# Queries, keys and values projected ahead of the attention loop, shifted copies stacked through memory

## The diff under test

Queries, keys and values of all batches are projected once in the prelude, four batches to a matmul for queries and keys, into `qflat`, `kflat` and `vv`; x is normalised earlier for that. The weights' columns are reordered, so that head h is feature row h modulo 16. Three shifted copies of the keys are stored to memory (`kd`) and loaded back into the block-diagonal tile `kbd`, whose zeros are set once. The taps are applied to the queries instead of the keys, by nine VectorE operations a batch two batches ahead; the result goes through memory (`qd`) into `qs`. The contraction of the score matmul has 128 rows, 24 of each 32 in use. Values shifted by one token are one transfer for all batches. The taps' softmax is computed on 128 partitions with the taps replicated by the weight matrix. `xnT` takes the place of half of the second expert weights, whose first loads move into the loop. The branch for other masks is adapted too.

```diff
+        def sp_causal(sp):
+            def keys(b, u):
+                sp.wait_ge(st_kd[b // 4], 16 * SHIFT3)
+                for hh in range(GHEADS):
+                    rows = slice(32 * hh, 32 * hh + SHIFT3 * HD)
+                    src = kd[b].rearrange("k (d n) t -> (k d) (n t)", n=H)[:, hh * HG * T:(hh + 1) * HG * T]
+                    sp.dma_start(kbd[u][rows, hh].rearrange("p g t -> p (g t)"), src).then_inc(ld_qk[u], 16)
+
+            def put_queries(b):
+                sp.wait_ge(s["c_qt"], 3 * b + 3)
+                sp.dma_start(qd[b].rearrange("k p t -> p k t"), qtap).then_inc(s["st_qd"], 16)
+
+            def queries(b, u):
+                sp.wait_ge(s["st_qd"], 16 * (b + 1))
+                for hh in range(GHEADS):
+                    rows = slice(32 * hh, 32 * hh + SHIFT3 * HD)
+                    src = qd[b].rearrange("k (d n) t -> (k d) (n t)", n=H)[:, hh * HG * T:(hh + 1) * HG * T]
+                    sp.dma_start(qs[u][rows].rearrange("p g t -> p (g t)"), src).then_inc(ld_qk[u], 16)
+
+            for b in range(2):
+                keys(b, b)
+            for b in range(2):
+                put_queries(b)
+                queries(b, b)
+            sp.wait_ge(s["v_sb"], B // 4)
+            sp.dma_start(v1[1:128].rearrange("p b h d -> p (b h d)"), vv[0:127].rearrange("p b h d -> p (b h d)")).then_inc(s["ld_v1"], 16)
+            for b in range(B):
+                if b + 2 < B:
+                    put_queries(b + 2)
+                    sp.wait_ge(s["c_conv"], (b + 1) * HG)
+                    keys(b + 2, b % 2)
+                    queries(b + 2, b % 2)
+                if b < GE // 2:
+                    load_w2(sp, GE // 2 + b)
...
+            for j in range(B // 4):
+                sp.wait_ge(s["qkT_sb"], 2 * j + 2)
+                if j == 0:
+                    sp.wait_ge(s["pads"], 2)
+                for k in range(SHIFT3):
+                    src = kflat[:, 4 * j * ROW + k:4 * (j + 1) * ROW + k].rearrange("p (b t) -> p b t", t=ROW)[:, :, 0:T]
+                    sp.dma_start(kd[4 * j:4 * j + 4, k].rearrange("b p t -> p b t"), src).then_inc(st_kd[j], 16)
...
             def products(b):
-                pool.wait_ge(s["c_act"], b * 5 + 1)
+                wait(pool, s["c_bandps"], b)
                 pool.tensor_tensor(bandw[:, 0:(BAND + 1) * BW].rearrange("p (n h) -> p n h", h=H),
                                    headmask[:].rearrange("p (o h) -> p o h", o=1).broadcast_to([128, 2 * BAND + 2, H]),
                                    Kband[:, b, :].rearrange("p (n o) -> p n o", o=1).broadcast_to([128, 2 * BAND + 2, H]), ALU.mult)
                 for lag in range(4):
-                    ins = pool.tensor_tensor(prod[:, lag, 1 + lag:T + 1], qk[:, 0, lag:], qk[:, 1, 0:T - lag], ALU.mult)
+                    ins = pool.tensor_tensor(prod[:, lag, 1 + lag:T + 1], qflat[:, b * ROW + 1 + lag:(b + 1) * ROW],
+                                             kflat[:, b * ROW + 1:(b + 1) * ROW - lag], ALU.mult)
                 ins.then_inc(s["c_prod"], 1)
-
-            def spread_keys(b, u, half):
...
-                for g in range(2 * half, 2 * half + 2):
-                    kg1 = ktap[:, g, :].rearrange("p (o t) -> p o t", o=1).broadcast_to([AROWS, GHEADS, T])
-                    ins = pool.tensor_tensor(kbd[u][:, g], kg1, gm, ALU.mult)
-                ins.then_inc(s["c_kbd"], 1)
...
+            pool.wait_ge(s["ehcopy"], B + QUAD)
+            pool.wait_ge(s["seq_pe"], 1)
+            pool.memset(qflat[:, 0:B * ROW + 4:ROW], 0.0)
+            pool.memset(kflat[:, 0:B * ROW + 4:ROW], 0.0).then_inc(s["pads"], 1)
+            pool.memset(vv[:, :, :, HD:HD + 1], 1.0).then_inc(s["pads"], 1)
+            pool.memset(v1[0:1], 0.0)
+            pool.memset(flat[:, FREE:FREE + 1024], 0.0)
+            pool.memset(prod[:], 0.0)
+            pool.memset(bandw[:, (BAND + 1) * BW:], 0.0)
+            pool.wait_ge(s["seq_pe"], 3)
+            pool.memset(eh_all[:], 0.0).then_inc(s["pads"], 1)
...
-            def plain(b, u):
-                act.activation(xb[u][:], xnT[:, b, :], ACT.Copy).then_inc(s["c_xb"], 1)
-                act.wait_ge(s["c_unit"], b * 7 + 1)
-                wait(act, s["c_prod"], b)
-                act.activation(qk.rearrange("p k t -> p (k t)"), bank[0][:, 0:2 * T], ACT.Copy).then_inc(s["c_act"], 1)
-
-            def queries(b, u, half):
-                act.wait_ge(s["c_unit"], b * 7 + 4 + half)
-                src = bank[1 - half][:, 0:2 * (T + 2)].rearrange("p (g t) -> p g t", g=2)
-                for r in range(3):
-                    ins = act.activation(qs[u][32 * r:32 * r + 32, 2 * half:2 * half + 2, :], src[32 * r:32 * r + 32, :, r:r + T],
-                                         ACT.Copy, scale=HD ** -0.5)
-                ins.then_inc(s["c_act"], 1)
...
+            def qk_copy(n):
+                dst, scale = ((qflat, HD ** -0.5), (kflat, 1.0))[n % 2]
+                j = n // 2
+                if n == 0:
+                    act.wait_ge(s["pads"], 1)
+                act.wait_ge(s["qkT_ps"], n + 1)
+                act.activation(dst[:, 4 * j * ROW:4 * (j + 1) * ROW].rearrange("p (b t) -> p b t", t=ROW)[:, :, 1:T + 1],
+                               bank[n % 4][:].rearrange("p (b t) -> p b t", b=4), ACT.Copy, scale=scale).then_inc(s["qkT_sb"], 1)
...
+        def v_copy(dve, j):
+            dve.wait_ge(s["v_ps"], j + 1)
+            if j == 0:
+                dve.wait_ge(s["pads"], 2)
+            dve.tensor_copy(vv[:, 4 * j:4 * j + 4, :, 0:HD], bank[4][:].rearrange("p (b h d) -> p b h d", b=4, d=HD)).then_inc(s["v_sb"], 1)
+
         def dve_causal(dve):
-
-            dve.tensor_copy(kernrep1.rearrange("b k (h d) -> b k h d", d=HD),
-                            kern[:].rearrange("b h (k o) -> b k h o", o=1).broadcast_to([B, TAPS, H, HD])).then_inc(s["kg_ready"], 1)
-            for hg in range(HG):
-                for k in range(3):
-                    taps3 = kern[:, hg * GHEADS:(hg + 1) * GHEADS, k::3].rearrange("b h (r o) -> b r h o", o=1)
-                    ins = dve.tensor_copy(kernrep[:, hg * 3 + k, :].rearrange("b (r h d) -> b r h d", r=3, d=HD),
-                                          taps3.broadcast_to([B, 3, GHEADS, HD]))
-            ins.then_inc(s["kg_ready"], 1)
-            dve.wait_ge(s["kg_ps"], 1)
+            def query_taps(b, r):
+                if r == 0:
+                    wait(dve, s["st_qd"], 16 * b)
+                    if b % 4 == 0:
+                        dve.wait_ge(s["qkT_sb"], b // 2 + 1)
+                else:
+                    dve.wait_ge(s["c_qt"], 3 * b + r)
+                for k in range(SHIFT3):
+                    src = qflat[:, b * ROW + r:b * ROW + r + T]
+                    w = taps9[:, 3 * r + k, b:b + 1]
+                    if r == 0:
+                        ins = dve.tensor_scalar(qtap[:, k, :], src, w, None, ALU.mult)
+                    else:
+                        ins = dve.scalar_tensor_tensor(qtap[:, k, :], src, w, qtap[:, k, :], ALU.mult, ALU.add)
+                ins.then_inc(s["c_qt"], 1)
+
+            for r in range(3):
+                query_taps(0, r)
             dve.memset(Kband[:, :, 2 * 8:2 * 8 + 2], 0.0)
             for n, (lag, al) in enumerate(BANDS):
                 for sub in range(2):
                     col, be = 2 * SLOT_OF[n] + sub, al - lag + sub
                     if -1 <= be <= 1:
                         tap_k = (al + 1) * 3 + be + 1
-                        ins = dve.tensor_scalar(Kband[:, :, col], bank[5][:, tap_k * B:(tap_k + 1) * B], HD ** -0.5, None, ALU.mult)
+                        ins = dve.tensor_copy(Kband[:, :, col], taps9[:, tap_k, :])
                     else:
                         ins = dve.memset(Kband[:, :, col], 0.0)
             ins.then_inc(s["kh_ready"], 1)
-            dve.wait_ge(s["kg_ps"], 2)
-            dve.tensor_copy(Kg.rearrange("p k b -> p (k b)"), bank[4][0:AROWS, 0:HG * 3 * B]).then_inc(s["kg_sb"], 1)
-            dve.wait_ge(s["kg_sb"], 1)
-
-            def keys(b, half):
...
-                        if k == 0:
-                            ins = dve.tensor_scalar(ktap[:, hg, :], src[:, g, 0:T], w, None, ALU.mult)
...
-                            ins = dve.scalar_tensor_tensor(ktap[:, hg, :], src[:, g, k:k + T], w, ktap[:, hg, :], ALU.mult, ALU.add)
...
-                ins.then_inc(s["c_dve"], 1)
+            for r in range(3):
+                query_taps(1, r)
+            for j in range(1, B // 4):
+                v_copy(dve, j)
...
-                if hg < 2 and there(b + 1, B):
-                    keys(b + 1, hg)
+                if hg < 3 and there(b + 2, B):
+                    query_taps(b + 2, hg)
...
+            dve.wait_ge(s["ld_x"], 32)
+            for b in range(B):
+                dve.bn_stats(stats[:, b + B, :], x[:, b, :])
+            deviations(D, B, 2 * B, lambda ins: ins.then_inc(s["x_var"], 1))
+
+            def normalise_x(lo, hi):
+                for b in range(lo, hi):
```

(189 more changed lines are left out.)

243 lines of the change are left out of this document (103 added, 140 removed).

## The computation

```python
# attention, on layernorm(x)
attn = einsum('bhqd,bhkd->bhqk', x@Wq, x@Wk) * hd**-0.5
eh = gelu(ln(ctx @ hist_W + hist_b)); aw = softmax(gelu(eh @ ctx_W1 + b) @ ctx_W2 + b, axis=1)
kp = gelu(ln(sum(eh * aw, 1) @ kg_W1 + b)) @ kg_W2 + kg_b2
kernels = softmax(kp.reshape(B, H, 9), -1)            # one 3 x 3 kernel per batch and head
attn = where(mask, 0, attn)                           # mask: future tokens
attn = conv3x3(attn, kernels)                         # padding 1
p = softmax(where(mask, -inf, attn), -1)
x = x + tanh(g_xattn) * ((p @ (x@Wv)) @ proj_W + proj_b)
# mixture of experts, on layernorm(x): top 2 of 32, capacity 154
x = x + tanh(g_ffn) * sum_k w_k * (gelu(xe @ w1 + b1) @ w2 + b2)
```

## Baseline

| | |
|---|---|
| time, median of 3 (range) | 457.02 us (455.1 to 458.69) |
| profiled execution: time, span | 458.65 us, 456.8 us |
| mean granted TensorE clock | 0.892 |
| busy: TensorE matmul, VectorE, ScalarE, GpSimd | 364.7, 292.9, 241.1, 240.3 us |
| first score matmul in the chain of waits | 80.39 us |

### Its profile

How to read it: one execution, slowest core, us unless ns; L and a number is a source line. 1 busy time by engine, 2 the same in 40 slices (tenths; PEclk the granted TensorE clock), 3 DMA queues, 4 the chain that set the end, 5 groups by cost and what they waited for, 6 DMA issues and landing times.

```text
span 456.8 us, 8476 instructions
## 1 busy us (share of the span) xinstructions
PE 364.7 (80%) x2443; PEld 306.3 (67%) x2468; DVE 292.9 (64%) x1010; ACT 241.1 (53%) x773; POOL 240.3 (53%) x390
## 2 busy tenths in 40 slices
PE   4388847999999999999999999951039988888920
PEld 3267336688888888888888888740028978777910
DVE  2993684666667788888988898764842323333326
ACT  1169153778787777778777787611004435334400
POOL 1043007765556755667756577231337777777730
PEclk9869865999999999999999999965557989999975
DMA  7579000000000000000001000001004868775136
GB/s 217 132 258 305 7 0 1 2 0 1 2 1 1 2 1 1 2 1 2 1 1 47 1 2 0 3 0 49 1 17 137 263 204 253 220 226 168 52 103 203
DMA packets 37898, 32.99 MB, mean 72 GB/s; under 512 B 5664, under 2 KB 30688, under 8 KB 37856
## 3 DMA queue, kind: packets, MB, share of 16 engines
q1 hardware_dynamic: 32912, 26.06, 18.6%
q0 software_dynamic: 2560, 5.25, 3.7%
q10 hardware_dynamic: 2384, 1.18, 0.9%
HBM read 25.66 MB, written 6.82 MB: 71 GB/s over the span
## 4 chain that ended last, share of the span: by engine, by line
PE 61%; DVE 15%; DMA 8%; POOL 6%; issue 6%; ACT 3%; DVEq 1%; SPq 0%; ACTq 0%; POOLq 0%
PE bank L1188 12%; PE bank L1204 10%; PE bank L1154 6%; PE bank L1194 6%; DMA ys_d<-eh_all,dest 5%; PE bank L1348 4%; PE bank L1340 4%; POOL x L569 3%; PE bank L1174 3%; PE bank L1251 3%; POOL ys_d L575 2%; PE bank L1274 2%; PE bank L1289 2%; PE bank L1187 2%; DVE eh_all L1043 1%
## 5 line engine op out<-in xcount | busy, mean ns | idle before, releaser
L624 ACT ACTIVATE p<-bank,room 128x128 f32<-128x128 f32 x256 | 73.2, 371 | 31.8 <-DVE room L827 31.8
L711 ACT ACTIVATE room<-bank,b 128x154 f32<-128x154 f32 x128 | 39.4, 391 | 75.0 <-PE bank L1340 75.0
L1188 PE MATMUL bank<-eh_all,room 96*128 96x512 f32 x128 | 65.5, 592 | 1.3
L489 POOL TENSOR_TENSOR eh_all<-room,groupmask 96x512 f32<-96x512 f32 x64 | 65.2, 1041 | 0.0
L1204 PEld LDWEIGHTS bank<-room,pT 128*128 128x128 f32 x512 | 62.2, 192 | 0.0
L1204 PE MATMUL bank<-room,pT 128*128 128x9 f32 x512 | 61.3, 247 | 0.0
L1194 PEld LDWEIGHTS bank<-ident,p 128*128 128x128 f32 x256 | 31.8, 140 | 32.9 <-issue 29.8
L501 POOL TENSOR_TENSOR room<-room 128x128 f32<-128x128 f32 x32 | 12.4, 408 | 72.9 <-ACT room L628 72.9
L824 DVE TENSOR_REDUCE room<-bank 128x4 f32<-128x512 f32 x64 | 43.2, 675 | 11.4 <-PE bank L1188 11.4
L569 POOL DMA_INDIRECT x<-xn_d,tok x40 | 38.8, 969 | 18.6 <-issue 10.7
L618 ACT ACTIVATE pT<-bank 128x512 f32<-128x512 f32 x64 | 38.6, 603 | 16.8 <-PE bank L1194 16.1
(11 more groups left out here) (226 smaller groups left out, 725.8 us busy)
## 6 DMA issues: line engine op xcount, KB each, us to landing
w1r<-in_w SPq DMA_DIRECT2D x32, 256.0 KB, 3.6
w2r<-in_w SPq DMA_DIRECT2D x32, 256.0 KB, 3.6
ys_d<-ohcol SPq DMA_DIRECT2D x8, 256.0 KB, 3.0
pre<-ys_d SPq DMA_DIRECT2D x8, 256.0 KB, 6.6
x<-in_ctxT SPq DMA_DIRECT2D x4, 256.0 KB, 5.4
x<-in_x SPq DMA_DIRECT2D x2, 512.0 KB, 10.2
xn_d<-xn SPq DMA_DIRECT2D x2, 512.0 KB, 3.3
x<-xn_d,tok POOLq DMA_INDIRECT x40, 3.6
```

What stands on the lines that cost most here:

```text
L489: ins = pool.tensor_tensor(kbd[u][:, g], kg1, gm, ALU.mult)
L624: ins = act.activation(p[hg % 2][:, hh, :], bank[2 + hg % 2][:, hh * T:(hh + 1) * T], ACT.Exp, bias=nm[u][:, h:h + 1])
L711: ins = act.activation(he[u % 2][:, c, :], bank[2 * (u % 2) + c // 2][:, (c % 2) * CAP:(c % 2 + 1) * CAP], ACT.Gelu, bias=b1[:, e, c:c + 1])
L1188: pe.matmul(bank[2 + hg % 2][:], qs[u][:, hg, :], kbd[u][:, hg].rearrange("p h t -> p (h t)"), start=False, stop=True).then_inc(s["c_conv" ...
```

## On the chip

The edit cost 4.4% of the run time.

The changed kernel takes 476.98 us (median of 4, 475.79 to 482.13) against 457.86 us of the kernel before (median of 4, 455.1 to 459.5): ratio 1.0441, 95% interval 1.036 to 1.0521. It is slower. The profiled execution is the longest of the four, 482.13 us with a span of 480.3 us, so its trace shows some 5 us more than the median.

The account below looks back on a forecast made before the run. The prediction took TensorE to bound the attention loop, with VectorE close behind after the change. From 457 us it took 42 us off for the loop and 2 us for the prelude: 413 us, range 401 to 428.

Parts of the forecast that it names:

- 42 us were forecast: Attention loop: 2.7 us less for each batch over 15.5 batches, 42 us in all.
- The transfers through memory are asked for one to two batches ahead, so they should hide: Attention loop: transfers through memory, issued one to two batches early, were expected to hide; no time was added for them.
- The route to slower that was named: Loop: TensorE, waiting for VectorE or a transfer, loses its clock; 18.2 us a batch, about 530 us; slower had chance 0.04.
- The prelude, predicted 2 us shorter: Prelude: batched projections come, tap transposes and batch 0's projections go; first score matmul 2 us before 80.39 us.
- TensorE's share of the loop: Loop: projections worth 3.2 us leave each batch of 13.6 us, nothing replaces them; TensorE needs 10.4 us a batch.
- What comes next: Loop: VectorE, near 10 us a batch, sometimes gives the exponentials' maximum late; 10.9 us a batch instead of TensorE's 10.4.
- Terms of VectorE: VectorE in the loop: from 11.4 us a batch, key taps take off 3.2, query taps add 2.7, spreading gives back some 1.
- The operation that had lain under GpSimd's spreading: VectorE, L421 in the loop: most of its 1055 ns goes with the block-diagonal spreading, some 1 us a batch back.
- The query taps: VectorE in the loop: nine operations a batch at about 0.3 us each, 2.7 us.

## Looking back

### Why the prediction was wrong

The prediction was 413 us, faster; measured were 476.98 us, 4.4% slower than before. The main cause is one transfer: the values shifted by one token, copied on chip as 127 rows. One of the 16 DMA engines carried all 1143 KB of it at 25 to 26 GB/s, 46.6 us long, and behind it TensorE stood still from 115 to 147 us. Cut into 112 and 15 rows, with nothing else changed, it landed in 6 us and the kernel took 442.43 us, ratio to the kernel before 0.9676 (0.964 to 0.9712): the transfer alone turns a gain of 3.2% into a loss. Cut by batches into two transfers that keep the 127 rows, the kernel took 477.81 us (one execution). Still, 442 us is not 413: even without the transfer the first score matmul came 19.4 us later where 2 us sooner was forecast, and the loop gave back 33.2 us where 42 us were forecast.

- **"The transfers through memory are asked for one to two batches ahead, so they should hide": this step failed.** It looked at how early a transfer is issued, not at how long it takes, and passed over the copy of the shifted values, which does not go through memory but is the largest single transfer behind the prelude: it stood in the sum at nothing, without a reason, and cost 34.5 us. The queries' and keys' transfers through memory did hide once that copy went in 112 and 15 rows: no engine waited for a transfer from 160 to 270 us. The price was visible in the diff as `v1[1:128]`, 127 rows. The Trainium skill (DMA: Bandwidth & Descriptors, section "Why a DMA increments its semaphore by 16 and not by 1") says that a transfer is served by the largest number of engines up to 16 that divides the slowest dimension of both sides, and gives 127 partitions as an example of one engine. The traces agree with that rule: a DMA share of 0.06 and 26 GB/s with 127 rows, some 6 us with 112 and 15.
- **The transfer also held what came behind it.** The store of batch 2's queries landed 37.4 us after its issue instead of 2.1; VectorE waited 33.3 us for it, so its query taps and with them maxima and exponentials stopped too. Whether the loop would have gone on had only one of the two waits been absent was not tried.
- **The clock.** The route to slower that was named, TensorE losing its clock through small waits, is not what happened: from 170 to 270 us the granted clock was 1.00, with small waits of TensorE in it. It was 0.50 while TensorE stood still, and still 0.50 from 162 to 165 us, after TensorE had started again at 147 us. In the profiled executions the transfer cost 40 us, all before the first projection of the attention output (168.3 against 128.2 us): 31.8 us of TensorE standing still and some 8 us more at the restart, with half the clock granted. How much of these 8 us the clock alone took was not tried.
- **The prelude, predicted 2 us shorter, became 19 us longer** (first score matmul at 99.3 us instead of 80.4 us). Most of it was the order of issue: twelve key stores had the issuing queue for 13.5 us up to 80.6 us, 6.7 us of it for issuing and 6.4 us waiting for the keys of later batches, the last of which were ready at 78.1 us; eight key loads came next, and the first queries' store, whose data were ready at 78.5 us, went out at 85.6 us; TensorE's last value projections waited 12.5 us for copies that stood on VectorE behind the second batch's query taps. With the stores of the later keys put off and those copies ahead, the first scores came at 85.0 us, 14.7 us sooner than with the shifted values cut alone, and the kernel took 7.4 us less: the query taps of the second batch now lay on VectorE ahead of the first maximum and took 7.2 us, where those of the first took 2.5, beside GpSimd's additions and products, and TensorE waited 5.0 us. The 4.6 us by which the first scores still came later than before no run explains; the projections and the round trip of the first queries lie there.
- **TensorE's share of the loop, predicted to fall by 3.2 us to 10.4 us a batch, held in kind.** A batch took 13.95 us before, by the distance of equal instructions, not 13.6: that number came from a count of the score matmuls' records over 160 us, which depends on where the stretch is cut, and this one ends inside the last batch, whose steps come 2.7 us apart where others take 3.5 us on average. With the shifted values cut and the band products ahead of the tail on GpSimd, TensorE is busy 99% and a batch takes 11.11 us. So 2.8 us of the 3.2 came.
- **What comes next was named wrongly.** The prediction had VectorE hold the loop at 10.9 us a batch, with near 10 us of work of its own. With the shifted values cut, the loop ran at 11.87 us a batch, 2.1 us less than before instead of 2.7. VectorE's work was about as summed, 93.4 of 110 us or 10.1 us a batch, but it was GpSimd's order that held the loop: the next batch's band products stood behind work that waits for the band's exponentials, and TensorE waited 5.7 of 110 us for them. Moving the products ahead took 10.5 us off by the medians and a batch from 11.87 to 11.11 us. GpSimd was busy only 44% there; a busy share did not show it.
- **Terms of VectorE.** The operation that had lain under GpSimd's spreading fell from 1055 to 341 ns: 0.7 us a batch, where the prediction took some 1 us. The query taps cost more, 471 ns for six of nine instead of 300; in the trace a group of three takes 0.87 us alone and 1.43 us while GpSimd forms products.

In sum, by the first and last score matmuls of the profiled executions: with the shifted values cut, 19.4 us are lost before the loop, 33.2 us won in it and 2.5 us behind it; the sum, 16.4 us, is the difference of the spans (456.8 and 440.4 us). The transfer put 40 us back on top in the profiled execution, 34.5 us by the medians. With the order of issue and of the products mended too, the kernel took 424.54 us, ratio 0.929 (0.9269 to 0.9312), inside the range of 401 to 428; that range was given for the kernel without these changes, so it bears nothing out.

### What to carry to other kernels

Look at the row count of every transfer in a diff before anything else about it: here 127 rows, a number that nothing up to 16 but 1 divides, ran on one engine at about 25 GB/s, while 112 and 15 rows did not, and what was queued behind the slow transfer was late with it. An early issue hides only what is shorter than the lead. When the busiest engine is relieved, look for the next limit in the order of each in-order queue, the issuing queue of the transfers too, not in the busy shares; and take the length of a loop turn from the distance between equal instructions.

### What the runs showed of the hardware

- A transfer on one DMA engine holds what is queued behind it: a store of 192 KB that lands in 2.1 us otherwise landed 37.4 us after its issue, and issuing the next transfers took 17.4 and 24.0 us in the run with two transfers of 127 rows.
- Fifteen rows are no such case: 135 KB in 15 rows landed 6.4 us after issue beside the 112 rows.
- Issuing twelve stores of 256 KB took the issuing queue 6.7 us, 0.36 to 0.88 us each; eight loads of 48 KB took 3.5 us. Issue of many transfers is not free when something urgent stands behind it.
- VectorE's operations on on-chip memory stretch while GpSimd works: a query tap from 0.29 to 0.48 us beside the band products, and the first three of a batch from 0.28 to 1.20 us each beside additions of 128x512 elements. The Trainium skill (Trainium Architecture — The Big Picture, section "What this means for kernel authors") names a port pair shared by VectorE and GpSimd as an exclusive lock; the stretching agrees, though no run here isolated it.
